# New order of all engines in the passes of a linear-attention and MoE kernel on one core

**Profiler page.** One profiled execution on the slowest core, in us unless ns is written; L12 is line 12 of the kernel. 1 busy time (PEld: TensorE's weight loads), 2 busy tenths in 40 slices (PEclk: granted clock), 3 DMA queues, 4 the chain that ended last, 5 costly groups with the idle time before them and its releaser, 6 DMA issues.

```text
span 672.4 us, 16016 instructions
## 1 busy us (share of the span) xinstructions
PE 581.9 (87%) x4909; PEld 410.6 (61%) x4909; DVE 476.7 (71%) x1897; ACT 470.7 (70%) x1138; POOL 443.4 (66%) x367
## 2 busy tenths in 40 slices
PE   4999999899897889995999999999999999998000
PEld 2576666476574557773777777777777777776000
DVE  3578999889988787773667666666666666665163
ACT  4888777678765358874888888888888887877000
POOL 4122277888878677770778888888888877878200
PEclk9999999899999989997999999999999999999555
DMA  9974888888775889965788888888888888886799
GB/s 289 353 196 141 251 251 275 244 295 264 230 244 175 268 283 327 356 233 159 134 140 146 145 137 144 145 144 141 141 148 145 145 141 139 139 142 76 233 411 385
DMA packets 122420, 140.42 MB, mean 209 GB/s; under 512 B 23586, under 2 KB 111170, under 8 KB 121794
## 3 DMA queue, kind: packets, MB, share of 16 engines
q1 hardware_dynamic: 89776, 97.29, 46.8%
q0 software_dynamic: 29040, 38.68, 34.1%
q10 hardware_dynamic: 3522, 3.44, 1.7%
HBM read 79.19 MB, written 64.89 MB: 214 GB/s over the span
## 4 chain that ended last, share of the span: by engine, by line
PE 61%; DMA 12%; DVE 11%; ACT 5%; issue 4%; SPq 3%; POOL 2%; POOLq 0%; ACTq 0%; DVEq 0%
PE psD L1285 12%; PE psK L1254 11%; PE psQ L1254 11%; DMA acc_scratch<-arena 8%; PE psT L1225 5%; PE psD L1353 3%; SPq L519 3%; PE psK L1307 2%; DMA W<-acc_scratch 2%; PE psQ L1307 2%; PE psV L1307 2%; PE psV L1276 2%; PE psT L1276 2%; PE psD L1431 2%; PE psT L1169 1%
## 5 line engine op out<-in xcount | busy, mean ns | idle before, releaser
L645 POOL DMA_INDIRECT acc_scratch<-arena x159 | 251.8, 1584 | 71.3 <-issue 38.7
L593 POOL DMA_INDIRECT xlist_scratch<-list_row,dest x128 | 136.0, 1062 | 38.8 <-issue 33.9
L1285 PE MATMUL psD<-W,arena 128*128 (+1 forms) x955 | 136.0, 273 | 0.0
L1069 DVE COPY arena<-psT 128x512 f16<-128x512 f16 x191 | 81.1, 425 | 69.2 <-PE psT L1225 68.4
L1254 PE MATMUL psK<-W,arena 128*128 (+1 forms) x576 | 110.3, 328 | 0.0
L1254 PE MATMUL psQ<-W,arena 128*128 (+1 forms) x570 | 108.2, 326 | 0.1
L1285 PEld LDWEIGHTS psD<-W,arena 128*128 128x128 f16 x955 | 85.6, 98 | 7.0 <-ACT arena L689 0.3
L1225 PE MATMUL psT<-ident,arena 128*128 128x128 f16 x764 | 74.3, 220 | 6.1 <-DMA arena<-xlist_scratch 6.1
L1225 PEld LDWEIGHTS psT<-ident,arena 128*128 128x128 f16 x764 | 58.3, 98 | 32.2 <-DMA arena<-xlist_scratch 6.4
L692 ACT ACTIVATE arena<-arena 128x192 f16<-128x192 f32 x191 | 69.2, 362 | 12.3 <-DVE arena L1091 0.6
L701 ACT ACTIVATE arena<-psD,arena 128x256 f32<-128x256 f32 x159 | 73.0, 459 | 4.4 <-DMA acc_scratch<-arena 4.0
(11 more groups left out here) (183 smaller groups left out, 1078.6 us busy)
## 6 DMA issues: line engine op xcount, KB each, us to landing
arena<-xlist_scratch SPq DMA_DIRECT2D x159, 136.0 KB, 2.8
W<-acc_scratch SPq DMA_DIRECT2D x24, 512.0 KB, 12.7
acc_scratch<-arena SPq DMA_DIRECT2D x16, 512.0 KB, 5.2
arena<-in_L_attn_x_dram SPq DMA_DIRECT2D x10, 512.0 KB, 5.3
arena<-in_L_ffn_down_w_dram SPq DMA_DIRECT2D x23, 192.0 KB
xlist_scratch<-pad_scratch SPq DMA_DIRECT2D x32, 136.0 KB
list_row<-xrow_scratch SPq DMA_DIRECT2D x32, 136.0 KB, 4.4
acc_scratch<-arena SPq DMA_DIRECT2D x33, 128.0 KB, 4.0
```

The costliest lines, as they stand in the source:

```text
L593: nc.gpsimd.indirect_dma_start(xlist[:, :], bass.IndirectOffsetOnAxis(ap=dest[:, n:n + 1], axis=0), list_row[j % LISTS][:, :], None).then_ ...
L645: nc.gpsimd.indirect_dma_start(acc[t % ACCS][:, :], bass.IndirectOffsetOnAxis(ap=token[:, (t - NT) % DEEP:(t - NT) % DEEP + 1], axis=0), y ...
L1069: nc.vector.tensor_copy(xT[t % 2].rearrange("p s c t -> p (s c t)"), psX[t % 2]).then_inc(xT_done, 1)
L1285: last = nc.tensor.matmul(psY[u], aT[u][0:height, part], weights(t - 2, GUW + q * H, H, height), start=(n == 0), stop=(n == len(parts) - 1))
```

**Starting point.**

| What | Before |
|---|---|
| median of 3 runs | 675.18 us (673.31 to 675.45) |
| profiled execution, its own time | 674.39 us |
| its span, first to last instruction | 672.4 us |
| PE busy | 581.9 us, 87% |
| DVE busy | 476.7 us, 71% |
| ACT busy | 470.7 us, 70% |
| POOL busy | 443.4 us, 66% |
| mean granted TensorE clock | 0.955 of full speed |

**Reference program.**

```python
x = x + attn(layernorm(x))      # x: 8 sequences x 512 tokens x 256
x = x + ffn(layernorm(x))

def attn(x):                    # 16 heads of 16
    q, k, v = split(x @ w_qkv); q, k = elu(q) + 1, elu(k) + 1
    kv   = scan(s = decay[head] * s + k * v)     # over the 512 tokens
    ksum = scan(s = decay[head] * s + k)
    den  = clip(sum_over_head_dim(q * ksum), 1e-6)
    return (q * kv / den) @ w_out

def ffn(x):                     # 32 experts, width 192, top 4, and a shared expert
    logits = x @ router_w.T + router_b
    rw = softmax(top4(logits)) * 1.8
    routed = sum over the 4 chosen e of rw * (silu(x @ gate_w[e].T) * (x @ up_w[e].T)) @ down_w[e].T
    return routed + shared_expert(x)
```

**Patch.** Each engine's instructions in a step are put in another order, and helper functions are cut finer so that this can be done. Five things stand out:

- VectorE: `phi` of the queries is parted from that of the keys; key work of sequence b goes ahead of and between `attend`; the choice of experts (`largest`, `largest_at`) moves from the end of a step to the next step; the denominators are clipped, then the logits added, then the denominators inverted.
- The logits go to bank 1 of `psD`; `den` in bank 0 waits for the residual sum (`x1_done`) instead of for the logits. The last row group and two of four logit groups of a sequence move to the next step on TensorE.
- Prep parts 7 and 8 move to the next step, and the load of the third expert's weights with them, to its start.
- GpSimd scatters 14 lists in each of five passes, 13 before, and 14 in the drain as before; 44 instead of 49 are left for the tile stage.
- Two small `tensor_scalar` operations become `tensor_tensor` ones with constant tensors, and the one-element memsets that part waits have one word each.

```diff
             return rows_listed[j % LISTS], 16 * K * (j // LISTS + 1)
 
...
         def evacuated(kind, n, b):
 
             if kind == "rank":
-                return picks_ranked, b - 1
+                return picks_ranked, b + 1
             if kind == "prep":
                 return prep_lo, 9 * b + n + 1
...
@@ -449,6 +451,9 @@
                 if b >= 3:
                     for j in range(FETCHED[b], FETCHED[b] + 2):
                         load_list(j)
+                if 1 <= b < NB:
+                    sp.wait_ge(prep_transposed, 9 * b)
+                    load_expert(sp, b, 2)
                 if st.after:
                     sp.wait_ge(prep_transposed, 9 * b + 3)
                     load_expert(sp, b + 1, 0)
...
-                if st.past:
-                    store_payload(b - 2)
...
                     sp.dma_start(x1_sb, xv[b]).then_inc(residual_loaded, 16)
+                if st.past:
+                    store_payload(b - 2)
...
-                if st.after:
-                    sp.wait_ge(prep_transposed, 9 * b + 9)
-                    load_expert(sp, b + 1, 2)
...
-                if st.past:
-                    number_rows(b - 2)
-                if b >= 3:
-                    list_some(0, 2)
                 if st.after:
                     root(0, b + 1)
                 if b >= 3:
-                    list_some(2, 6)
-                if st.now:
-                    k_sum_product(b)
+                    list_some(0, 4)
+                if st.past:
+                    number_rows(b - 2)
                 if st.before:
                     root(1, b - 1)
                 if b >= 3:
-                    list_some(6, 11)
+                    list_some(4, 5)
+                if st.now:
+                    k_sum_product(b)
+                if b >= 3:
+                    list_some(5, 11)
                 if st.now:
                     kv_sum_product(b, 0)
-                if b >= 3:
-                    list_some(11, 12)
-                if st.now:
                     kv_sum_product(b, 1)
-                list_some(12 if b >= 3 else 0, 20)
+                list_some(11 if b >= 3 else 0, 20)
...
             def step(st):
                 b = st.b
                 if st.now:
                     k_parts(b, 0)
-                if b >= 1:
-                    for n in range(6, 9):
-                        prep_low(b - 1, n)
-                if st.before:
-
-                    act.wait_ge(den_inverted, b)
-                    nc.scalar.activation(attn_words.rearrange("p (n d) -> p n d", d=D), rden[:, :].unsqueeze(2).to_broadcast([P, TS * HEADS, D]), ACT.Copy).then_inc(rden_spread, 1)
-                if st.now:
+                if st.before:
+                    prep_low(b - 1, 6)
+                    prep_high(b - 1, 7)
+                    spread_reciprocals(b - 1)
+                    prep_high(b - 1, 8)
+                if st.now:
+                    prep_high(b, 0)
+                if st.before:
+                    prep_low(b - 1, 7)
+                    prep_low(b - 1, 8)
+                if st.now:
+                    prep_low(b, 0)
+                    prep_high(b, 1)
+                    prep_high(b, 2)
+                if st.after:
+                    norm_in(b + 1)
+                if b + 2 < NB:
+                    act.wait_ge(xn_ready, TS * (b + 1))
+                    act.dma_start(x_sb[b % 2], xv[b + 2]).then_inc(x_loaded[b % 2], 16)
+                if st.now:
+                    prep_low(b, 1)
                     q_parts(b, 0)
-                    for n in range(0, 3):
-                        prep_high(b, n)
+                    prep_low(b, 2)
+                    prep_high(b, 3)
+                    k_parts(b, 1)
+                    prep_high(b, 4)
+                    prep_low(b, 3)
+                    prep_high(b, 5)
+                    q_parts(b, 1)
                 if st.past:
                     share_out(b - 2)
                 if b == NB:
                     for n in range(STAGES):
                         for p in range(PARTS):
                             late_high(n, p)
-                if st.now:
-                    for n in range(0, 3):
-                        prep_low(b, n)
-                if st.after:
-                    norm_in(b + 1)
-                if b + 2 < NB:
-                    act.wait_ge(xn_ready, TS * (b + 1))
-                    act.dma_start(x_sb[b % 2], xv[b + 2]).then_inc(x_loaded[b % 2], 16)
-                if st.now:
-                    for n in range(3, 6):
-                        prep_high(b, n)
-                    k_parts(b, 1)
-                    for n in range(3, 6):
-                        prep_low(b, n)
-                    q_parts(b, 1)
-                if st.after:
-                    xn_out_high(b + 1)
                 if st.before:
 
...
@@ -806,18 +819,23 @@
                     rows_hi(b - 1, 0)
                     rows_hi(b - 1, 1)
                 if st.after:
-                    xn_out_low(b + 1)
+                    xn_out_high(b + 1)
+                if st.now:
+                    prep_low(b, 4)
+                    prep_low(b, 5)
+                if st.after:
+                    xn_out_low(b + 1, 0)
+                if st.now:
+                    prep_high(b, 6)
+                if st.after:
+                    xn_out_low(b + 1, 1)
                 if st.before:
                     for j in range(TS):
-                        act.wait_ge(xn2_transposed, TS * (b - 1) + j + 1)
-                        nc.scalar.activation(xT2[j % 2].rearrange("p s c t -> p (s c t)"),
-                                             bank_of("xn2", j)[:, 0:H].bitcast(f16), ACT.Copy).then_inc(xT2_ready, 1)
-                if st.now:
-                    for n in range(6, 9):
-                        prep_high(b, n)
+                        xT2_out(b - 1, j)
 
             xn_out_high(0)
-            xn_out_low(0)
+            for c in range(HC):
+                xn_out_low(0, c)
             steps(step)
...
@@ -828,18 +846,29 @@
             def norm_stats(n, src, b):
                 for j in range(TS):
                     nc.vector.bn_stats(stats[n][:, j], src[:, j]).then_inc(ln_stats[n], 1)
-                wait_apart(dve, ln_stats[n], TS * b + TS)
+                wait_apart(dve, ln_stats[n], TS * b + TS, n)
                 for j in range(TS):
                     nc.vector.bn_aggr(mv[n][:, j], stats[n][:, j]).then_inc(ln_aggr[n], 1)
+
+            def norm_vare(n, b):
                 if n == 0 and b >= 1:
                     dve.wait_ge(ln_shift, b)
-                wait_apart(dve, ln_aggr[n], TS * b + TS)
-                nc.vector.tensor_scalar(vare[n][:, :], mv[n][:, :, 1], LN_EPS, None, ALU.add).then_inc(ln_vare[n], 1)
-                if n == 0:
-                    nc.vector.tensor_scalar(less, mv[0][:, :, 0], -1.0, None, ALU.mult).then_inc(ln_less, 1)
-
+                wait_apart(dve, ln_aggr[n], TS * b + TS, 2 + n)
+                nc.vector.tensor_tensor(vare[n][:, :], mv[n][:, :, 1], eps_words[:, :], ALU.add).then_inc(ln_vare[n], 1)
+
...
@@ -861,16 +890,31 @@
 
             def add_logits(b):
 
-                dve.wait_ge(logits_ready, TS * b)
-                nc.vector.tensor_tensor(logits[:, :, :], psD[:, 0, 0:TS * E].rearrange("p (j e) -> p j e", e=E),
+                dve.wait_ge(logits_ready, TS * (b + 1))
+                nc.vector.tensor_tensor(logits[:, :, :], psD[:, 1, 0:TS * E].rearrange("p (j e) -> p j e", e=E),
                                         rb[:, :].unsqueeze(1).to_broadcast([P, TS, E]), ALU.add).then_inc(logits_done, 1)
 
+            def clip(b):
+
+                dve.wait_ge(den_ready, b + 1)
+                nc.vector.tensor_scalar(rden[:, :], psD[:, 0, 0:TS * HEADS], DEN_EPS, None, ALU.max).then_inc(den_clipped, 1)
+
             def invert(b):
 
-                dve.wait_ge(den_ready, b)
-                nc.vector.tensor_scalar(rden[:, :], psD[:, 0, 0:TS * HEADS], DEN_EPS, None, ALU.max).then_inc(den_clipped, 1)
-                dve.wait_ge(den_clipped, b)
+                dve.wait_ge(den_clipped, b + 1)
                 nc.vector.reciprocal(rden[:, :], rden[:, :]).then_inc(den_inverted, 1)
+
+            def largest(b):
+
+                wait_apart(dve, logits_done, b + 2, 4)
+                for j in range(TS):
+                    nc.vector.max(top8[:, j], logits[:, j]).then_inc(top_done, 1)
+
...
+            def phi_k(b, c):
+
+                dve.wait_ge(k_acted, HC * b + c + 1)
                 nc.vector.scalar_tensor_tensor(kphi[c], kv[c], 1.0, kphi[c], ALU.min, ALU.add).then_inc(kphi_done, 1)
-                dve.wait_ge(q_acted, n + 1)
...
+            def attend(b, c):
+
+                if c == 0:
+                    dve.wait_ge(rden_turned, b + 1)
+                    dve.wait_ge(qkv_done, HC * (b + 1))
+                nc.vector.tensor_tensor(attnT[:, c, :], kvsum[c], psD[:, c, :], ALU.mult).then_inc(attn_done, 1)
...
```

(217 more changed lines are left out.)

162 lines of the change are left out of this document (104 added, 58 removed).

**Forecast.** VectorE and TensorE together were taken to set the pace. Of 1.2 us per step off VectorE's chain about half, 0.6 us, was counted over seven steps: 4 us in all, giving 671 us, range 664 to 679 us.

**After the run.** New time over old: 1.0107, so slower.

The changed kernel takes 680.66 us (median of 10 runs, 677.65 to 685.36), the kernel before 673.14 us beside it (671.37 to 676.79). The ratio is 1.0107, 95% interval 1.0077 to 1.0136: 7.5 us slower by the medians. The profiled execution took 677.99 us, one of the fastest, with a span of 676.1 us against 672.4 us before: the two traces show 3.7 us of the 7.5. An execution more than 1.5% above the fastest one of its kernel counts as slow, and the ratios leave it out while the medians don't.

What follows compares the result with a forecast made beforehand.

Steps and rivals of the forecast that it cites:

- GpSimd has about 5 us to spare: In the window steps of 26.7 us, GpSimd was taken to have about 5 us free, enough for the 1.06 us scatter.
- The gain of 1.2 us a pass on VectorE's chain, halved to 0.6 us: Covered waits take 1.2 us per step off VectorE's chain; TensorE gives back about half, 0.6 us over seven steps.
- The waits for ScalarE and for the logits: VectorE's row split behind ScalarE's copy, 0.4 us per step covered; logits added later behind TensorE's earlier work, 0.3 us.
- The wait for the denominators: VectorE's wait for the denominators, 0.7 us in two steps, was said to stay.
- Some of the wait for the residual store is covered: VectorE's second norm waits 1.7 us in two steps; the queries' phi ahead of it should cover 0.5 us per step.
- the strongest way to the other side: Third expert's load just ahead of the residual store delays it: each of seven steps loses about 0.8 us net, 681 us.
- a landing 1.5 us longer: Assumption behind 681 us: the residual store's landing grows from 5.2 us by 1.5 us and this wait ends last.
- The fourteenth scatter counts as zero, and so do the five fewer in the tile stage: GpSimd's extra scatter, 1.06 us per step, fits its spare 5 us; five fewer in the tile stage also gain nothing.
- beside a TensorE that is full there: In the tile stage TensorE was taken as full, so five fewer scatters beside it count as zero.

**Why the prediction was wrong.**

The change was forecast to win 4 us; it cost 7.5 us (680.66 against 673.14 us).

**The main cause: the new order has no room for the list scatters, most of all on GpSimd.** That the loss hangs on the scatters is shown. With them the new order's first tile starts 8.0 us later than the old one's. With all of them moved behind the passes it starts at the same time (232.7 against 232.5 us, one execution each), and a pass of the new order takes 23.9 us at full clock, one of the old order 25.1 us. With the scatters the old order keeps 25.1 us in its undisturbed passes, and the new order takes 25.7 to 29.3 us. From GpSimd's kv products of one pass to those of the next it is 27.6 us on average over five passes (221.38 less 83.35 us, by five), 25.8 us before, and the chain of waits from 87 to 224 us is nearly all GpSimd's.

That GpSimd alone is the limit isn't shown. Moving the scatters also took transfers out of the passes. With 13 instead of 14 scatters a pass in the new order, GpSimd's share of that chain was far smaller and the time no better (686.60 us). With GpSimd's old order in the new kernel GpSimd had 1.55 us of waits for VectorE in every pass, and the time was 683.02 us. What these runs leave is the loop of GpSimd, VectorE and the transfers between them, in which GpSimd was full in the changed kernel's trace; which member of it costs how much is not shown.

**The step that failed: "GpSimd has about 5 us to spare".** It was read from busy time, 21.5 of 26.7 us. The page of before showed what was missing: the group of the scatters had 38.8 us idle ahead of 128 instructions, 33.9 us of it put down to issue, 0.3 us for each. Thirteen scatters take 13 x 0.3 = 3.9 us more than their busy time, and about 1 us was left. The old order with one more scatter a pass bears this out: from the first `attend` (the product that finishes attention) to the first tile it took 207.3 instead of 201.5 us, 5.8 us for five scatters of about 1.3 us each with their gaps. With so little room a stretched instruction or a late input can lengthen the pass: in the changed kernel GpSimd's scatters between the kv products took 1.19 us on average, 1.12 us before.

**The gain of 1.2 us a pass on VectorE's chain, halved to 0.6 us: the gain was real.** The two passes without scatters got 1.2 and 0.8 us shorter (23.7 and 24.4 us against 24.9 and 25.2), and without any scatters it was 1.2 us at full clock, not half of it. The waits for ScalarE and for the logits went as foretold, from 0.9 and 0.7 us in two passes to 0.0 and 0.2. The wait for the denominators, said to stay at 0.7 us, grew to 1.8. What was wrong was to carry this over to the passes with scatters.

**"Some of the wait for the residual store is covered": it grew** from 1.7 to 8.3 us in two passes. The danger was named as the strongest way to the other side, with 681 us. That the time came so close is luck, as the price rested on a landing 1.5 us longer, and the median grew only from 5.2 to 5.7 us. Two things were missed. The store was issued up to 2.0 us after the sum, behind the loads of two experts, since TensorE's prep parts 7 and 8 and with them the third expert's load moved into the same pass. And nothing was covered: the queries' phi went ahead of the norm, but the placing of the rows moved from ahead of the norm to behind it, so that VectorE was ready for the norm 4.0 us after the sum in both passes, against 5.1 and 4.0 us before. In the second of the two passes the store was hardly late (0.65 us), but released the norm only 7.5 us after its issue.

With the third expert's load first, then the list loads, the store and only then the other expert's load, the kernel took 677.26 us, 1.0041 of the time of before instead of 1.0107. With the store ahead of both loads it took 692.24 us, as TensorE then waited 20.8 us for the weights. So the queue order carries part of the loss: 0.66% of the 1.07, with an uncertainty of 0.38%. With this queue order and ScalarE copying the next sequence's high halves ahead of the normed rows, as before the change, the gain didn't show again (682.47 us, 1.0133). With the queue order alone the passes of the profiled execution, the slowest of ten, still took 27.5 us, with the norm waiting for the root that GpSimd takes of the variance (6.3 us) instead of the store.

**"The fourteenth scatter counts as zero, and so do the five fewer in the tile stage": the sum was right for the old order and both parts wrong.** In the old order 14 lists changed the time by a factor of 1.0005 (0.9978 to 1.0032). But this was a cost and a gain that cancel: the passes ended 4.1 us later in the traces, and TensorE's wait for the lists ahead of the first routed tile fell from 6.1 to 1.1 us. That wait stood in the page's group of the transposes and contradicts "beside a TensorE that is full there":

```profile
L1225 PE MATMUL psT<-ident,arena 128*128 128x128 f16 x764 | 74.3, 220 | 6.1 <-DMA arena<-xlist_scratch 6.1
```

The new order with 13 lists was slow as well, 1.0157, and waited 7.7 us for the lists.

**What stays open.** How the 8 us of the passes split between GpSimd's amount of work, the stretched instructions, the late store, the traffic of the scatters and the granted clock. Nor do the traces, 3.7 us apart, show where the rest of the 7.5 us of the medians lies. Three of the new order's passes ran below full clock in the profiled execution and one of the old order's, and such a pass takes 2 to 3 us more; TensorE also idled more (14.3 us of waits for the high halves that ScalarE copies, up to 3.7 us each), but letting ScalarE copy those halves ahead of the normed rows again, as before the change, didn't lower the time (684.84 us, 1.0118). Whether the clock is cause or effect no run here tells. GpSimd's old order in the new kernel changed nothing (683.02 us, 1.0108), so the order of GpSimd's own instructions alone isn't to blame; that it is how they meet those of the other engines is what is left, and not shown.

**What to carry to other kernels.**

Before calling an engine free, add the idle time that the profile puts down to issue ahead of its instructions: 0.3 us beside each 1.0 us scatter turned 5 us of room into about 1 us. When a reordering moves work across a pass boundary, follow the transfers that the moved work gates, and look at what they now stand ahead of in the issuing queue. A gain measured where a second engine is idle (here the passes without scatters) says nothing of the passes in which it is full.

**What the runs showed of the hardware.**

In these traces some instructions of VectorE and GpSimd take far longer where the two overlap. In the kernel before, the norm's `tensor_scalar` took 408 ns (median) and never more than 521 ns. In the changed kernel GpSimd's key product comes right behind its root, or with one scatter between, and the root can also release the norm, so that the two meet: one of the norm's instructions took 2268 ns. With the store moved ahead of the first expert's load it was 2274 ns, and four of them in a row took 3.25 us instead of 1.4 us while GpSimd multiplied from 129.62 to 130.90 us:

```profile
128.46 3.25 DVE L891 TENSOR_SCALAR arena<-arena,mv,rstd 128x256 f32<-128x256 f32 x4 [1.03 <-POOL rstd L583]
...
129.62 1.28 POOL L572 TENSOR_TENSOR W<-W 128x512 f32<-128x512 f32 x1
```

The other way round, scatters mostly took 0.96 us, but two took 3.19 us, one of them beside VectorE's split of the rows and its scan (133.12 to 136.31 us in the changed kernel); the longest of the kernel before took 1.97 us.

The Trainium skill, SBUF — State Buffer, section "Who interferes with whom", says that VectorE and GpSimd share one pair of SBUF ports, and that `tensor_scalar` in its two-port modes, or a VectorE instruction with two SBUF inputs against a GpSimd one that reads SBUF, holds it or waits for it for the whole instruction. The stretched norm and the stretched scatter would fit such a lock: 2.27 instead of 0.41 us beside a product of 1.28 us, and 3.19 instead of 0.96 us. No run here shows in which mode the norm ran or whether a scatter reads SBUF in this sense, and none tells the port from another shared resource.
